# First chunk: B spread into two banks in turn, delta and du on VectorE in halves; the convolution by VectorE from PSUM, no folded weights

**Profiler page.** One profiled execution on the slowest core, in us unless ns is written; L12 is line 12 of the kernel. 1 busy time (PEld: TensorE's weight loads), 2 busy tenths in 40 slices (PEclk: granted clock), 3 DMA queues, 4 the chain that ended last, 5 costly groups with the idle time before them and its releaser, 6 DMA issues. The chain is left out here.

```text
span 854.4 us, 9035 instructions
## 1 busy us (share of the span) xinstructions
PE 788.0 (92%) x2704; PEld 491.4 (58%) x2704; DVE 660.8 (77%) x822; ACT 535.4 (63%) x906; POOL 658.8 (77%) x344
## 2 busy tenths in 40 slices
PE   6386764999999999999999999999999899999998
PEld 3132332656666666666666666666666656666664
DVE  4477867988899979997898789997899889733232
ACT  3669646865687577866786568756876676332221
POOL 1599758999799979997999979997999989920000
PEclk9698887999999999999999999999999999999999
DMA  6153111111032112211121102211221112000000
GB/s 205 51 188 135 62 57 57 49 46 44 23 88 62 51 37 76 63 49 50 51 68 57 48 17 86 63 50 37 64 62 51 61 41 80 16 1 13 0 1 13
DMA packets 34065, 48.48 MB, mean 57 GB/s; under 512 B 3488, under 2 KB 15968, under 8 KB 33888
## 3 DMA queue, kind: packets, MB, share of 16 engines
q1 hardware_dynamic: 34016, 47.90, 17.9%
HBM read 45.53 MB, written 2.36 MB: 56 GB/s over the span
## 5 line engine op out<-in xcount | busy, mean ns | idle before, releaser
L827 POOL TENSOR_TENSOR hc<-ring,c_tile 128x1024 f32<-128x1024 f32 x121 | 287.5, 2379 | 52.2 <-DVE ring L674 41.9
L283 PE MATMUL xb<-h_hi,gu_hi 128*128 128x512 f32 x512 | 284.8, 556 | 9.5 <-ACT p_tile L554 4.2
L554 ACT ACTIVATE p_tile<-xb 128x512 f32<-128x512 f32 x256 | 151.9, 598 | 220.1 <-PE xb L285 211.8
L302 PE MATMUL acc<-p_tile,wd 128*128 128x512 f32 x512 | 259.5, 591 | 0.0
L680 DVE TENSOR_TENSOR p_tile<-xb,p_tile 128x512 f32<-128x512 f32 x256 | 174.6, 682 | 99.6 <-PE xb L285 81.9
L835 POOL TENSOR_TENSOR y<-y,hc 128x1024 f32<-128x1024 f32 x105 | 250.5, 2386 | 1.0
L674 DVE TENSOR_TENSOR_SCAN ring<-ring,carry,dbu 128x512 f32<-128x512 f32 x192 | 243.2, 1270 | 0.2
L285 PE MATMUL xb<-h_hi,gu_lo 128*128 128x512 f32 x512 | 202.5, 395 | 0.0
L284 PE MATMUL xb<-h_lo,gu_hi 128*128 128x512 f32 x512 | 202.0, 394 | 0.0
L662 DVE TENSOR_TENSOR dbu<-b_bank,du 128x1024 f32<-128x1024 f32 x128 | 157.5, 1230 | 48.7 <-PE b_bank L255 27.5
L530 ACT ACTIVATE ring<-delta,a_neg 128x512 f32<-128x512 f32 x256 | 170.4, 715 | 16.6 <-POOL delta L846 9.1
(11 more groups left out here) (86 smaller groups left out, 509.7 us busy)
## 6 DMA issues: line engine op xcount, KB each, us to landing
c_tile<-c_rows SPq DMA_DIRECT2D x128, 256.0 KB, 3.1
p_tile<-in_w_gu SPq DMA_DIRECT2D x8, 512.0 KB, 4.7
tok<-in_x SPq DMA_DIRECT2D x8, 256.0 KB, 4.4
x<-in_x SPq DMA_DIRECT2D x8, 256.0 KB, 2.8
wd<-in_w_d SPq DMA_DIRECT2D x1, 2048.0 KB, 10.0
out_tokens<-x SPq DMA_DIRECT2D x8, 256.0 KB, 3.6
c_tile<-in_conv_rows SPq DMA_DIRECT2D x1, 512.0 KB, 5.6
hc<-in_w_mod SPq DMA_DIRECT2D x1, 384.0 KB, 4.5
```

The source lines that it names most:

```text
L283: nc.tensor.matmul(to[:], w_hi, h2_hi[:, c % 2, :], start=True, stop=False)
L302: nc.tensor.matmul(acc[:], wd[:, b, :], p_tile[:, q % GROUP, :], start=(b == 0), stop=(b == NB - 1)).then_inc(down_done, 1)
L554: nc.scalar.activation(p_tile[:, q % GROUP, :], bank_of["g", q][:], ACT.Silu).then_inc(silu_done, 1)
L827: nc.gpsimd.tensor_tensor(to, ring[:, s % SLOTS], c_tile[:, s % C_SLOTS].unsqueeze(1).to_broadcast([P, HALVES, L]), ALU.mult).then_inc(mul ...
```

**Timings so far.**

- median of three runs: 858.58 us
- the profiled execution's own time: 856.16 us
- its span in the profile: 854.4 us
- TensorE matmul busy: 788.0 us (92%)
- VectorE busy: 660.8 us (77%)
- GpSimd busy: 658.8 us (77%)
- ScalarE busy: 535.4 us (63%)
- mean granted TensorE clock: 0.973

**Task.**

```python
h  = layernorm(x) * (1 + ca) + sa
xs, res = split(h @ W_in.T)                      # 256 channels each
xc = silu(causal_depthwise_conv(xs, conv_w, k=4) + conv_b)
dt, Bm, Cm = split(xc @ W_x.T)                   # 64, 16, 16
delta = softplus(dt @ W_dt.T + b_dt)
A = -exp(A_log)
state[n] = exp(delta * A[:, n]) * state[n] + (delta * xc) * Bm[n]     # over the tokens
y  = sum_n state[n] * Cm[n]
x  = x + ga * ((y * silu(res)) @ W_out.T)
h  = layernorm(x) * (1 + cb) + sb
x  = x + gb * sum_e (silu(h @ Wg[e]) * (h @ Wu[e])) @ Wd[e]
```

**Patch.** The projection is one fp32 matmul a half with plain weights. ScalarE takes it from PSUM times the last tap plus the bias into xc and keeps the last three columns for the next chunk; VectorE adds the other three taps from PSUM (with a small operation on the kept columns each, except at the start of a sequence), and ScalarE applies Silu in place. In the first chunk rows of B are spread alternately into b_bank and into acc, one step further ahead; and its delta and du are made by VectorE in halves, by log(1 + exp(min(z, 20))) and the maximum with z, where ScalarE and GpSimd made them before at full width. The low parts of the expert weights are split at other steps, and what waits for them waits for single experts. Places in all the tables are moved.

```diff
+VECTOR_DELTA = (0,)
...
-PE_AT = {"pre_turn": -43,
-         "in_x": ((-36, -36, -36, -35), (-29, -28, -28, -28)),
-         "x_proj": -22,
-         "dt_proj": (-16, -14),
-         "res_proj": (8, 9),
+PE_AT = {"pre_turn": -45,
+         "in_x": (-39, -31),
+         "x_proj": -21,
+         "dt_proj": (-15, -14),
+         "res_proj": (7, 9),
          "out_proj": 36,
          "post_turn": 41,
          "ft_turn": 80}
-PE_FIRST = {"pre_turn": 3,
-            "in_x": ((5, 6, 7, 9), (7, 9, 9, 11)),
-            "x_proj": 11,
-            "dt_proj": (12, 12),
-            "res_proj": (9, 15)}
-ACT_AT = {"pre_apply": -69,
-          "take_h1": -65,
-          "take_xc": (-51, -37),
-          "take_xdbl": -27,
-          "take_z": (-14, -10),
-          "softplus": -10,
-          "silu_gate": (26, 27),
+PE_FIRST = {"pre_turn": 4, "in_x": (5, 9), "x_proj": 11, "dt_proj": (13, 15), "res_proj": (11, 23)}
...
-SPLIT_AT = (4, 5, 7, 9, 21, 23, 25, 30)
-DVE_AT = {"residual": 94, "post_stats": 99, "rest_of_h2": 109, "add_ffn": 204, "pre_stats": -117}
-DVE_FIRST = {"pre_stats": 7}
-POOL_AT = {"rstd": (-49, 38), "rest_of_b": -21, "finish_delta": -11}
-POOL_FIRST = {"rstd": 0, "rest_of_b": 11, "finish_delta": 25}
-GATES_AT = ((-2, 2, 2, 3, 3, 4, 5, 6),
-            (0, 1, 1, 2, 2, 3, 3, 4),
-            (-1, 0, 3, 3, 3, 3, 4, 4),
-            (2, 3, 3, 3, 3, 4, 5, 5))
...
+          "ffn_out": 151,
+          "take_xs": (-55, -43)}
+ACT_FIRST = {"pre_apply": 8,
+             "take_h1": 10,
+             "take_xc": (20, 25),
+             "take_xdbl": 28,
+             "take_z": (29, 40),
+             "softplus": (42, 43),
+             "silu_gate": (23, 67),
+             "take_xs": (17, 19)}
+SPLIT_AT = (1, 1, 3, 10, 18, 20, 24, 30)
...
+          "conv": ((-88, -87, -86), (-73, -71, -70)),
+          "cap": (-44, -28),
+          "raise": (-25, -14)}
...
+DVE_FIRST = {"pre_stats": 9, "conv": ((23, 25, 31), (30, 36, 37)), "cap": (43, 55), "raise": (44, 81)}
...
+LO_AT = (0, 1, 3, 5, 6, 6, 6, 7)
...
+        def b_place(s):
+
+            return acc if s < N and s % 2 == 1 else b_bank
...
-            def in_x(c, hf, k):
-                if k == 0:
-                    take(("xs", c, hf), xc_ready, HALVES * c + hf + 1)
-                    pe.wait_ge(h1_ready, c + 1)
-                last = nc.tensor.matmul(bank_of["xs", c, hf][:], w_conv[:, k, hf * P:(hf + 1) * P],
-                                        h1_ext[:, c % 2, k:k + L], start=(k == 0), stop=(k == K - 1))
-                if k == K - 1:
-                    last.then_inc(xs_done, 1)
+            def in_x(c, hf):
+                to = take(("xs", c, hf), conv_done, HALVES * c + hf + 1)
+                pe.wait_ge(h1_ready, c + 1)
+                nc.tensor.matmul(to[:], w_in_sb[:, hf * P:(hf + 1) * P], h1_ext[:, c % 2, K - 1:], start=True,
+                                 stop=True).then_inc(xs_done, 1)
...
             def x_proj(c):
                 to = take(("xp", c), bhi_ready, c + 1)
-                pe.wait_ge(xc_ready, HALVES * (c + 1))
-                for hf in range(HALVES):
+                for hf in range(HALVES):
+                    pe.wait_ge(xc_ready, HALVES * c + hf + 1)
                     last = nc.tensor.matmul(to[:], w_x_sb[:, hf, :], xc[:, hf, :], start=(hf == 0), stop=(hf == 1))
                 last.then_inc(xp_done, 1)
...
-                if s > 0:
+                if 2 <= s < N:
+                    pe.wait_ge(mul_done, s - 1)
+                elif s >= N:
                     pe.wait_ge(mul_done, s)
-                nc.tensor.matmul(b_bank[:], pick[:, n:n + 1].to_broadcast([P, P]), b_split[:, c % 2, :], start=True,
+                nc.tensor.matmul(b_place(s)[:], pick[:, n:n + 1].to_broadcast([P, P]), b_split[:, c % 2, :], start=True,
...
-                    pe.wait_ge(lo_done, NE)
+                if q % FB == 0 and q < NB:
+                    pe.wait_ge(lo_done, q // FB + 1)
...
+                elif b == 0:
+                    pe.wait_ge(mul_done, N)
...
+            def take_xs(c, hf):
+
+                src = bank_of["xs", c, hf]
+                if c > 0:
+                    act.wait_ge(du_ready, HALVES * c)
+                act.wait_ge(xs_done, HALVES * c + hf + 1)
+                nc.scalar.activation(halo[:, c % 2, hf, :], src[:, L - K + 1:], ACT.Copy)
+                nc.scalar.activation(xc[:, hf, :], src[:], ACT.Identity, scale=cols[:, hf, 2 + K - 1:2 + K],
+                                     bias=cols[:, hf, 0:1]).then_inc(xs_kept, 1)
+
             def take_xc(c, hf):
-                if c > 0:
-                    act.wait_ge(du_ready, c)
-                act.wait_ge(xs_done, HALVES * c + hf + 1)
-                nc.scalar.activation(xc[:, hf, :], bank_of["xs", c, hf][:], ACT.Silu,
-                                     bias=cols[:, hf, 0:1]).then_inc(xc_ready, 1)
...
-            def softplus(c):
-                act.wait_ge(z_ready, HALVES * (c + 1))
-                nc.scalar.activation(log_part[:], log_part[:], ACT.Exp, scale=-1.0).then_inc(sp_step, 1)
-                act.wait_ge(sp_step, c + 1)
-                nc.scalar.activation(log_part[:], log_part[:], ACT.Ln, bias=1.0).then_inc(sp_ready, 1)
+            def softplus(c, hf):
+
+                part = log_part[:, hf, :]
+                if c in VECTOR_DELTA:
+                    act.wait_ge(z_capped, HALVES * (delta_count(c) - 1) + hf + 1)
+                    nc.scalar.activation(part, part, ACT.Exp).then_inc(sp_step, 1)
+                    act.wait_ge(sp_step, HALVES * c + hf + 1)
+                    nc.scalar.activation(part, part, ACT.Ln, bias=1.0).then_inc(sp_ready, 1)
+                elif hf == 0:
+                    act.wait_ge(z_ready, HALVES * (c - delta_count(c) + 1))
+                    nc.scalar.activation(log_part[:], log_part[:], ACT.Exp, scale=-1.0).then_inc(sp_step, HALVES)
+                    act.wait_ge(sp_step, HALVES * (c + 1))
+                    nc.scalar.activation(log_part[:], log_part[:], ACT.Ln, bias=1.0).then_inc(sp_ready, HALVES)
...
+                    if n == 0:
+                        act.wait_ge(delta_ready, HALVES * c + hf + 1)
...
+                    act.wait_ge(lo_done, STAGED + q // 2 + 1)
...
+            def conv(c, hf, lag):
+
+                count = HALVES * c + hf + 1
+                src, w = bank_of["xs", c, hf], cols[:, hf, 2 + K - 1 - lag:2 + K - lag]
+                if lag == 1:
+                    dve.wait_ge(xs_kept, count)
+                else:
+                    dve.wait_ge(conv_step, (K - 2) * (count - 1) + lag - 1)
+                if c % CB > 0:
+                    nc.vector.scalar_tensor_tensor(out=xc[:, hf, 0:lag], in0=halo[:, (c - 1) % 2, hf, K - 1 - lag:],
+                                                   scalar=w, in1=xc[:, hf, 0:lag], op0=ALU.mult, op1=ALU.add)
+                last = nc.vector.scalar_tensor_tensor(out=xc[:, hf, lag:], in0=src[:, 0:L - lag], scalar=w,
+                                                      in1=xc[:, hf, lag:], op0=ALU.mult, op1=ALU.add)
+                last.then_inc(conv_step, 1) if lag < K - 1 else last.then_inc(conv_done, 1)
+
+            def cap(c, hf):
+                dve.wait_ge(dt_done, HALVES * c + hf + 1)
+                if c > 0:
+                    dve.wait_ge(delta_ready, HALVES * c)
+                nc.vector.tensor_scalar(log_part[:, hf, :], bank_of["dt", c, hf][:], cols[:, hf, 1:2], CAP, ALU.add,
+                                        ALU.min).then_inc(z_capped, 1)
+
+            def raise_(c, hf):
+
+                if c > 0:
+                    dve.wait_ge(exp_done, N * c)
+                dve.wait_ge(sp_ready, HALVES * c + hf + 1)
+                nc.vector.scalar_tensor_tensor(out=delta[:, hf, :], in0=bank_of["dt", c, hf][:], scalar=cols[:, hf, 1:2],
+                                               in1=log_part[:, hf, :], op0=ALU.add, op1=ALU.max).then_inc(delta_ready, 1)
+
+            def first_du(hf):
+                dve.wait_ge(delta_ready, hf + 1)
+                nc.vector.tensor_tensor(du[:, 0, hf, :], delta[:, hf, :], xc[:, hf, :], ALU.mult).then_inc(du_ready, 1)
...
-                last = nc.vector.tensor_tensor(w_conv[:, k, :], w_in_sb[:, 0:D], conv_b[:, k, :], ALU.mult)
...
+            for hf in range(HALVES):
+                for lag in range(1, K):
+                    conv(0, hf, lag)
+            cap(0, 0)
+            cap(0, 1)
+            for hf in range(HALVES):
+                raise_(0, hf)
+                first_du(hf)
...
             def finish_delta(c):
-                if c > 0:
+                if c not in VECTOR_DELTA:
                     pool.wait_ge(exp_done, N * c)
-                pool.wait_ge(sp_ready, c + 1)
-                nc.gpsimd.tensor_tensor(delta[:], z_pos[:], log_part[:], ALU.add).then_inc(delta_ready, 1)
-                pool.wait_ge(delta_ready, c + 1)
+                    pool.wait_ge(sp_ready, HALVES * (c + 1))
```

(192 more changed lines are left out.)

**Estimate beforehand.** The prediction took TensorE to bound the kernel from 140 us on, with VectorE and GpSimd close behind after the change. It summed 858.6 - 19.5 (convolution) - 5.5 (start) - 4 (first chunk) = 829.6 us, predicting 830, range 815 to 846.

**Effect.** Run time went up by 1.7%.

The changed kernel takes 871.18 us, the median of four runs (869.88 to 872.61), beside 858.79 us for the kernel before: 12.4 us slower. The quotient of these two medians is 1.0144; the ratio on record is 1.0167, with a 95% interval of 1.0146 to 1.0187, which would be 14 us. By either the kernel is slower.

The account below looks back on a forecast made before the run.

Parts of the forecast that it names:

- the load that the convolution puts on VectorE in a chunk: Scan chunk: VectorE gets about 4.6 us more on 79.3, so 84, beside TensorE's 85 and GpSimd's 83.
- six tiny ones: VectorE's tiny multiply-adds per chunk, counted with six of 128x512 at 680 ns in about 4.6 us more.
- TensorE bounds the middle: From 140 us on TensorE binds: busy 398.9 of 400 us between 240 and 640 us, a chunk about 90 us.
- relief of 5.2 us a chunk: Scan: six of eight fp32 convolution matmuls leave each chunk, an estimated 5.2 us less TensorE work, 85 left.
- 19.5 for the convolution: Scan: 3 us gained for each of six and a half chunks, 19.5 us.
- VectorE's full load: Scan: three engines stand within 2 us of each other, so not the whole 5.2 us comes through.
- the 3 counted: Scan: 3 us gained in each chunk out of TensorE's 5.2 us.
- The start: Before the scan: delta and du halves on VectorE start the first product near 28 us, not 33.34: 5.5 us less.
- The first chunk: First scan chunk: two banks remove the wait for each row of B, GpSimd's work stays; 4 us less.
- The strongest way to the other side: Scan: convolution holds a gate-matmul PSUM bank, TensorE stalls 6 us a chunk, some 863 us; slower by over 0.3%: 0.08.

**Why the prediction was wrong.**

The prediction was 830 us, 29 us faster; the change made the kernel 12.4 us slower (871.2 for 858.8 us).

The main cause of the measured outcome is the wait of VectorE for GpSimd in the small multiply-adds of the convolution, those on 1 to 3 columns with both tensor inputs in SBUF. The changed kernel has 36 of them, which took 31.9 us, up to 2.29 us each, and 30 of them ended when the running GpSimd operation ended. With nothing changed but that their operand came from PSUM, they took 7.5 us and the kernel 841.4 us, 16 us faster than before and 30 us faster than the changed kernel. The step that failed is the load that the convolution puts on VectorE in a chunk. The prediction had "six tiny ones: about 4.6 us more": six large multiply-adds (the taps, 509 to 511 columns) at 0.68 us are 4.1 of that, so the six tiny ones were put at 0.5 us together, without a row to show it. The taps took 0.74 us, 4.4 a chunk, near the estimate; the tiny ones took 31.9/6 = 5.3 us in the mean of the six chunks that have them, ten times what they were put at. VectorE's addition was thus some 9.7 us a chunk, twice the estimate, on an engine with 10.7 us of room in 90.

Point by point:

- That TensorE bounds the middle held, and of its relief of 5.2 us a chunk most comes through if nothing else grows: with neither taps nor tiny ones on VectorE from the second chunk on, the kernel took 829.1 us and a steady chunk 89.0 in place of 92.2. Beside the kernel with the convolution left on TensorE and only the first chunk's part changed (850.8 us), that is 21.7 us; the prediction had counted 19.5 for the convolution, but with VectorE's work in it. That this run lies at the predicted 830 us is no support for the sum: it leaves out most of the convolution.
- That VectorE's full load would eat part of it was right in kind. Even with the tiny operations short, a steady chunk took 90.4 us, so 1.8 us came through, not the 3 counted, and the whole kernel stood 12.4 us above the one without taps, which also gave the PSUM bank back earlier. What of that comes from the size of VectorE's load, what from the order in which its taps stand and what from the bank, for which the gate matmuls' weight loads still waited 12.5 us between 240 and 640 us, no run separated.
- The start was forecast at 5.5 us less and gave 3.5: the first product began at 29.8 us in place of 33.3. The shorter matmuls gave nothing beyond what the taps and ScalarE's pass over the projection took, as the prediction said: with the convolution on TensorE the same delta and du in halves began it at 29.3. Runs with the same code for this part began it between 28.9 and 30.1, so the gap between 29.3 and 29.8 says nothing, and the 28 forecast was about 1 to 2 us too early.
- The first chunk was forecast at 4 us less and took 5.8 more, 81.2 for 75.4 us. The banks and halves did bring 4.1 us, as the run with that part alone shows (71.3 us). But the second chunk's convolution is made in that chunk, which the forecast for it left out: VectorE went from 15.96 busy of 20 us between 40 and 60 to 19.57. With the tiny operations reading PSUM the chunk took 72.2 us, and with neither taps nor tiny ones 69.0.
- The strongest way to the other side was named as the PSUM bank that the taps hold against the gate matmuls. The trace of the changed kernel shows such waits, 21.0 us between 240 and 640 us, and they invite that reading. But with the bank given back before the taps, and all VectorE work kept, the kernel took 877.9 us: the waits moved to other lines. An estimated 6 us of that are waits which the trial itself added; without them it would stand at about the changed kernel's time, not at the 10 to 18 us less that the bank would have given. A wait row names the last link; the late link was VectorE itself.

Why removing 24.4 us of small operations gave about 30 was not settled. Part of it may be TensorE's clock, which stood more often at the lower of its two levels, 1.2 GHz in place of 2.4: the granted mean is 0.948 in the changed kernel and 0.967 with the operand in PSUM, and the busy time of 2608 matmul records in each falls from 774.6 to 763.3 us. Between 440 and 640 us the changed kernel has 0.98 and 0.97, its three falls there each coming with a pause of TensorE of 2.4 to 2.5 us, and the run with the operand in PSUM has 1.00. No run separated the clock from the rest.

**What to carry to other kernels.**

Where VectorE and GpSimd both run nearly full, look at each new VectorE operation for where its tensor inputs lie, before looking at its size: with two inputs in SBUF it can cost what is left of a GpSimd operation (here up to 2.3 us), even for one column. Reading one input from PSUM took the wait away here, though the run that did it computed other values in the edge columns, so a form that is also right is not shown; nor was such edge work tried on another engine. And when moving work from a full engine, add up what the receiving engine really has left. When a consumer's wait names a producer, free the resource and keep the work as a test before calling the resource the cause.

**What the runs showed of the hardware.**

- 36 VectorE multiply-adds on one to three columns with both tensor inputs in SBUF took from 0.19 to 2.29 us. 30 of them started while a GpSimd operation ran and ended within 0.05 us of its end; the six that met none took 0.19 to 0.22 us. With one input in PSUM all 36 took 0.19 to 0.22 us.
- VectorE operations with one tensor input in SBUF were not held: 32 statistics operations on 128 columns of `tok` took 263 to 295 ns, 28 of them started while a GpSimd operation ran, and the 48 taps took 722 to 750 ns, 37 of them started so.
